# Reordering VectorE's step in the woven last stage of a four-layer convolution kernel, with the spectrum's matmul one step ahead

## The edit

On VectorE a step's order was box_add, pyramid piece, spec_add, sums_low. It becomes spec_add, pyramid piece, box_add, sums_low. On PE spec ran ahead of box1 in the step of its own channel; now it runs behind box1 and a step earlier, with the first one ahead of the loop. Operations, buffers and waits by name are the same.

```diff
             pe.wait_ge(S["scales_ready"], 1)
             cols(1)
+            spec(0)
             for n in range(STEPS + 1):
...
                 if m is not None:
                     low2(m)
-                if n < C * B:
-                    spec(n)
                 if 2 <= n < C * B + 2:
                     box1(n - 2)
+                if n + 1 < C * B:
+                    spec(n + 1)
...
-                if 4 <= n < C * B + 4:
-                    box_add(n - 4)
+                if n < C * B:
+                    spec_add(n)
                 for lag, last_lag, stage in ((0, 0, columns_start), (1, 1, columns_end), (2, 2, right), (6, 7, odd_rows), (11, 11, pyramid_add)):
                     m = group_at(n, lag, last_lag)
                     if m is not None:
                         stage(m)
-                if n < C * B:
-                    spec_add(n)
+                if 4 <= n < C * B + 4:
+                    box_add(n - 4)
                 if 2 <= n < C * B + 2:
                     sums_low(n - 2)
```

## What the kernel has to compute

```python
# x: (4, 32, 256, 256) float32; _gn normalises over 16 groups of 2 channels
x = x + conv3x3(_gn(x), weight) + bias
x = x + irfft2(modes32x32(rfft2(_gn(x))) * Wc)     # spectral layer, 32 x 32 modes
x = x + box_filter(_gn(x), r=8)                    # 17 x 17 mean, zero padded
x = x + wavelet_pyramid(_gn(x), levels=3)          # low-pass, every 2nd sample, into the top left quarter
```

## The kernel as it stood

| | |
|---|---|
| median of three runs | 1119.83 us |
| profiled execution, its own time | 1120.53 us |
| its span in the trace | 1118.7 us |
| PE busy in the span | 1017.4 us (91%) |
| VectorE (DVE) busy in the span | 950.6 us (85%) |
| ScalarE (ACT) busy in the span | 618.9 us (55%) |
| first and last start of spec_add (L1170) | 611.1 and 1043.6 us |
| one copy of box1's sums to f16 on ScalarE (L750) | 0.60 us |
| VectorE's waits for that copy from 745 to 1043 us | 2.0 us in all, 4 times |
| PE's waits for box_add (L1179) from 745 to 1043 us | 13.0 us in all, 17 times |

### Its profile

How to read it: one execution, slowest core, us unless ns; L and a number is a source line. 1 busy time by engine, 2 the same in 40 slices (tenths; PEclk the granted TensorE clock), 3 DMA queues, 4 the chain that set the end, 5 groups by cost and what they waited for, 6 DMA issues and landing times.

```text
span 1118.7 us, 28050 instructions
## 1 busy us (share of the span) xinstructions
PE 1017.4 (91%) x11330; PEld 920.7 (82%) x11330; DVE 950.6 (85%) x2130; ACT 618.9 (55%) x1271; POOL 316.7 (28%) x212
## 2 busy tenths in 40 slices
PE   0699999999999999999897999899989999899786
PEld 0699999999899999999785888687768777787564
DVE  7478877878588876998896788899999999999997
ACT  5423254324523354214564777677876777777765
POOL 0244113430244113441230444332322232223100
PEclk9999999999999999999998999999998999999989
DMA  9665078623975079600007000002442344441245
GB/s 385 253 229 200 1 303 326 230 85 123 363 255 185 19 301 340 239 22 1 1 2 290 13 1 1 1 1 114 151 151 83 144 151 151 124 179 62 91 188 226
DMA packets 27452, 167.40 MB, mean 150 GB/s; under 512 B 3168, under 2 KB 3296, under 8 KB 11872
## 3 DMA queue, kind: packets, MB, share of 16 engines
q1 hardware_dynamic: 23904, 141.04, 34.6%
q10 hardware_dynamic: 3456, 25.17, 5.5%
HBM read 107.47 MB, written 58.72 MB: 149 GB/s over the span
## 4 chain that ended last, share of the span: by engine, by line
PE 50%; DVE 39%; ACT 4%; issue 4%; POOL 1%; DMA 1%; SPq 0%; DVEq 0%; ACTq 0%; POOLq 0%
PE ps L392 9%; PE ps L393 9%; PE ps L394 9%; PE ps L421 6%; DVE conv_mem L1174 5%; PE ps L529 4%; DVE x L1179 4%; DVE x L1170 4%; PE ps L541 4%; DVE x L1257 4%; DVE work L1225 4%; DVE work L1231 3%; DVE x L1243 3%; DVE bst L982 2%; PE ps L554 2%
## 5 line engine op out<-in xcount | busy, mean ns | idle before, releaser
L392 PE MATMUL ps<-Whi,conv_mem 128*128 128x128 f16 x2048 | 345.6, 220 | 10.7 <-DVE conv_mem L954 6.7
L393 PE MATMUL ps<-Wlo,conv_mem 128*128 128x128 f16 x2048 | 345.6, 220 | 0.0
L394 PE MATMUL ps<-Whi,conv_mem 128*128 128x128 f16 x2048 | 345.5, 220 | 0.0
L852 POOL TENSOR_TENSOR conv_mem<-x,conv_mem 128x512 f16<-128x512 f32 x128 | 148.4, 1160 | 310.9 <-ACT conv_mem L743 310.9
L392 PEld LDWEIGHTS ps<-Whi,conv_mem 128*128 128x128 f16 x2048 | 201.2, 98 | 11.7 <-DVE conv_mem L954 6.8
L393 PEld LDWEIGHTS ps<-Wlo,conv_mem 128*128 128x128 f16 x2048 | 201.3, 98 | 0.0
L394 PEld LDWEIGHTS ps<-Whi,conv_mem 128*128 128x128 f16 x2048 | 201.3, 98 | 0.0
L832 POOL TENSOR_TENSOR conv_mem<-conv_mem 128x1161 f16<-128x1161 f32 x31 | 71.9, 2320 | 237.2 <-ACT conv_mem L645 198.7
L529 PE MATMUL ps<-cst,work 128*128 128x256 f32 x512 | 138.7, 395 | 0.0
L541 PE MATMUL ps<-boxm,conv_mem 128*128 128x256 f16 x1024 | 134.2, 275 | 0.0
L976 DVE SCALAR_TENSOR_TENSOR x<-ps,small,x 128x1024 f32<-128x1024 f32 x64 | 82.2, 1284 | 53.7 <-PE ps L394 53.3
(11 more groups left out here) (213 smaller groups left out, 1913.8 us busy)
## 6 DMA issues: line engine op xcount, KB each, us to landing
x<-x_pairs SPq DMA_DIRECT2D x32, 1024.0 KB, 6.8
out<-x SPq DMA_DIRECT2D x32, 1024.0 KB, 5.4
x_dram<-x ACTq DMA_DIRECT2D x24, 1024.0 KB, 7.7
x<-x_dram SPq DMA_DIRECT2D x24, 1024.0 KB, 6.4
conv_mem<-x_blocks SPq DMA_DIRECT2D x32, 580.5 KB, 3.9
work<-x_blocks SPq DMA_DIRECT2D x32, 580.5 KB, 3.9
x<-coeff SPq DMA_DIRECT2D x8, 1024.0 KB, 8.1
cst<-const SPq DMA_DIRECT2D x1, 1282.0 KB, 22.0
```

Source lines behind the costliest of these rows:

```text
L392: mm(o, xh, Whi[:, d, :], start=d == 0, stop=False)
L393: mm(o, xh, Wlo[:, d, :], start=False, stop=False)
L394: last = mm(o, xl, Whi[:, d, :], start=False, stop=d == 3)
L852: gp.tensor_tensor(xlo[n % 4].rearrange("p r w -> p (r w)"), X[1 - n // C % 2][:, n % C, :, :].rearrange("p r w -> p (r w)"), xhi[n % 4].r ...
```

## Forecast, written ahead of the run

VectorE was taken as the bound from step 41 on, PE before; stalls of 0.3 to 0.7 us in about 22 groups add 7 to 15 us, giving 1132 us, between 1119 and 1142, with a 0.72 chance of slower.

## Measured

Slower: a run takes 0.53% more time than it did.

The changed kernel takes 1125.78 us (1125.58 to 1127.17) against 1119.78 us of the kernel before in the same runs: a ratio of 1.0053, 95% interval 1.0036 to 1.0071, so 6 us slower. The direction was forecast and the range held, but 12 us were forecast, and the way there was another one.

The account below looks back on a forecast made before the run.

Parts of the forecast that it names:

- VectorE stalls 0.3 to 0.7 us in every group of four steps, 7 to 15 us in all: In the 87 steps from 41 on, about 22 groups: VectorE stands still once per group, waiting at the subtraction.
- The chain named: From a box addition's end through box2, pyramid matmuls, box1 and ScalarE's copy to the next subtraction: 4.42 us against VectorE's 3.71.
- The way to no loss that the prediction named: PE, nearly saturated, reaches box2 later than the box addition, so the wait falls into slack: about 1118 us.
- the change removes no work, so at most VectorE's little idle time can be gained: From step 41 on, operations only move within a step; VectorE works 79.62 of 80 us, so little can be gained.
- PE is close behind, at 77.36 of 80 us: In the 87 steps from 41 on, PE is nearly saturated, just behind the bound VectorE at 79.62 us.
- nothing happens before step 41: Before step 41 PE is the bound and its own work per step is the same, so no effect is expected.

## Review

### Why the forecast was right in direction and wrong in size and cause

The pyramid's pieces on VectorE are columns_start, columns_end, right and pyramid_add; rows1, low2 and low3 are its matmuls on PE, box1 and box2 those of the box filter. The subtraction is VectorE's last operation of a step, on box1's sums; GpSimd has a subtraction of its own, on the spectrum's sum. A group is four steps, which bring one more group of channels through the pyramid; the steps that carry pyramid, box filter and spectrum together are the woven ones.

**The measured loss.** The change made the kernel 6 us slower, 1125.78 against 1119.78 us. Most of that lies in few steps, not in the steady groups of woven steps, which take 14.88 us for 14.92. In these few steps the new order puts the box addition behind a pyramid piece, and box2 on PE waits for the box addition. With the box addition put back ahead of the pyramid piece only in the steps behind the last spectrum addition the kernel took 1122.62 us, and with the three steps that make an image's norms put back as well 1119.97 us, the time of before, though nearly all woven steps kept the new order. PE's half of the change gains some 3 us (1116.95 us alone), VectorE's half costs some 9, and 5.6 of these come back with those few steps.

**The forecast: VectorE stalls 0.3 to 0.7 us in every group of four steps, 7 to 15 us in all.** The chain named is there, from the box addition through box2, low3 and rows1, but the prediction let it end at the subtraction alone. There it costs 0.32 us a group. It has an earlier end: columns_start itself waits for rows1, since it overwrites what rows1 reads, and this wait of 1.03 us a group was left out. The timeline of the changed kernel:

```profile
924.90 1.23 DVE L1226 SCALAR_TENSOR_TENSOR work<-x 128x1024 f32<-128x1024 f32 x1 [1.05 <-PE ps L565]
...
930.25 0.63 PE L554 MATMUL ps<-boxm,conv_mem 128*128 128x136 f16 x8 [0.94 <-DVE x L1180]
...
933.84 0.69 DVE L1175 TENSOR_TENSOR conv_mem<-ps,conv_mem 128x512 f16<-128x512 f32 x1 [0.32 <-ACT conv_mem L751]
...
938.72 1.02 PE L565 MATMUL ps<-work,cst 128*128 128x256 f32 x4
```

It is a ring: VectorE waits for PE ahead of columns_start, two box additions later PE waits for VectorE ahead of box2, and from there PE works without a gap to the next rows1. It set the pace at 14.88 us a group. With the box addition moved ahead of columns_end a group went to 14.29 us and the kernel to 1115.72; at equal busy time of VectorE this order is worth 0.35 us a group. The way to no loss that the prediction named, PE reaching box2 later than the box addition, did not come: from 745 to 1041 us PE waited 25.2 us for box additions, where it had waited 13.0.

**The forecast: the change removes no work, so at most VectorE's little idle time can be gained.** This step failed most. VectorE's 79.62 of 80 us were not all work. GpSimd's subtraction ran beside the pyramid's pieces and held them up. The timeline of the kernel before has it, with columns_start of 1.78 us from 941.13 us on:

```profile
940.67 1.16 POOL L852 TENSOR_TENSOR conv_mem<-x,conv_mem 128x512 f16<-128x512 f32 x1 [2.54 <-ACT conv_mem L743]
```

GpSimd ends 0.70 us into a piece that takes 1.21 us alone: 0.57 us more. In the changed kernel a pyramid_add starts 0.04 us after GpSimd, 1.12 us before its end, and the pair takes 2.26 instead of 1.28 us, 0.98 more:

```profile
1045.19 1.16 POOL L853 TENSOR_TENSOR conv_mem<-x,conv_mem 128x512 f16<-128x512 f32 x1 [3.55 <-ACT conv_mem L744]
1045.23 2.26 DVE L1258 TENSOR_TENSOR x<-x,work 64x512 f32<-64x512 f32 x2
```

In both the loss is the overlap less 0.13 to 0.14 us. That is a wait to GpSimd's end, not a shared rate. The Trainium skill, "SBUF — State Buffer", section "Who interferes with whom", states that a VectorE instruction with two SBUF inputs contends with a GpSimd instruction that reads SBUF, and that this contention is an exclusive lock; these two places agree. The new order puts GpSimd beside the spectrum additions, whose other operand is in PSUM and which stay at 0.74 us. From 745 to 1041 us the five lines of pieces fell from 128.5 to 98.8 us, if the two forms of right are added (15.5 + 11.1 and 10.9 + 7.9). Those 29.7 us paid for the new waits: 19.6 us ahead of columns_start, where 0.2 stood before, and 9.8 at the subtraction, where 2.0 stood. So the woven steps came out even: 14.88 us a group for 14.92. Cutting GpSimd's subtraction to a sixteenth took the pieces of the kernel before to their short times (columns_start 1226 ns) and the kernel to 1086.25 us, but the changed one only to 1111.37: where no relief is left to win, the change costs 25 us. That the direction came out as forecast was in good part luck, since the stall that it rested on was paid for and the loss arose in steps that it had not priced.

**The forecast: PE is close behind, at 77.36 of 80 us.** It needs 13.70 us a group, not 14.4: that is the pace with GpSimd cut short, where PE has no gap. Held back often, it showed 86.39 us of busy time in six groups of the kernel before, 14.4 a group; that was not its need.

**The forecast: nothing happens before step 41.** A small gain does. At step 2 the changed kernel leads by 1.23 us (some 0.9 of it already ahead of the loop, where nothing was changed) and at step 38 by 3.03: 0.05 us a step, all on PE. The spectrum's matmul takes 0.92 us to the next start behind box2 and 0.86 behind box1.

**What was left out.** The prediction counted the steps that carry pyramid, box filter and spectrum, up to step 127. Behind them 4.3 us were lost, and 3 us at steps 106 to 108, where VectorE makes an image's norms. There PE's wait for the box addition grew from 3.34 to 4.28 us, and the granted clock of the ten microseconds around it fell from 0.83 to 0.66; with the box addition put back there the wait was 2.87 us and the clock 1.00.

**What stays open.** About 3 of VectorE's 9 us; the traces put part of it at the entry to the woven steps and at step 74. With GpSimd cut short the changed kernel gains 14.4 us, 9 of them at the entry and at the image boundaries. The traces show shorter waits of PE there (2.83 for 4.28 us at step 106) and a higher clock in two of the three places, but no run tested the two apart. Nor is it shown what holds the best order at 14.29 us a group, above PE's 13.70.

### What to carry to other kernels

An engine that is busy all the time may be waiting inside its instructions for another engine: compare an instruction's duration with the shortest of its own kind, and look at what runs beside it where it is long. When an order inside a loop is moved, follow each wait to the first instruction that needs it, on both engines and around the whole ring, and price the ends and boundaries of the loop as stages of their own: there 5.6 us came back by shifting one operation in seven steps.

### What was not expected of the hardware

VectorE's instructions with all operands in SBUF, among them the plain scale and offset of right (744 to 531 ns), were held by GpSimd's subtraction. Those with one operand in PSUM were not: the box additions, beside which it ran before the change, took 737 ns on the mean of 78 there and 740 after, and the spectrum additions, beside which it ran after, 735 ns. One microsecond more of idle time ahead of a matmul (4.28 for 3.34 us) went with a granted clock of 0.66 instead of 0.83 over the ten microseconds around it, and with 2.87 us of idle time it was 1.00; at another boundary 4.28 and 2.84 us both went with 0.83.
